# Attention scores of a batch: 16 heads x 100 queries as 13 row tiles of up to 128

## The diff under test

A batch's 16 heads x 100 queries are one run of 1600 rows, cut at multiples of 128. Of its four steps the first has four tiles (512 rows), the next two three tiles each (384 rows), and the last three tiles of 128, 128 and 64 (320 rows). The second half of the last three steps holds one tile where it held two. The queries against keys and the context are stored batch by batch (four segments of 100 columns a head, 1600 apart) in place of head by head (400 adjacent columns); the output projection reads such a strided operand, the low part of the queries is written by two instructions in place of one, and the transposed probabilities have two buffers of 512 and 384 columns in place of two of 400.

```diff
+ROWS = HEADS * SEQ
+FIRST_TILE = (0, 4, 7, 10, -(-ROWS // P))
...
+def tiles_of(g):
...
+    return [(i, min(P, ROWS - (FIRST_TILE[g] + i) * P)) for i in range(FIRST_TILE[g + 1] - FIRST_TILE[g])]
...
+def rows_of(g):
+    return slice(FIRST_TILE[g] * P, min(FIRST_TILE[g + 1] * P, ROWS))
...
 def attention0(core, w_ternary, ln_next):
...
-    qp_sum, qp_hi, qp_lo = Steps(core, "qp_sum"), Steps(core, "qp_hi"), Steps(core, "qp_lo")
+    qp_sum, qp_hi, qp_lo = Steps(core, "qp_sum"), Steps(core, "qp_hi"), Steps(core, "qp_lo", per=2)
...
-        qp = core.sb(ctx, "qp", [P, 2, HEADS, CH], F16)
-        cT = core.sb(ctx, "cT", [P, 2, HEADS, CH], F16)
-        pT = core.sb(ctx, "pT", [P, 2, 2, 3, CH], F16)
-        small = core.sb(ctx, "sm0", [SEQ, 3, 3, 4], F32)
+        qp = core.sb(ctx, "qp", [P, 2, CB, ROWS], F16)
+        cT = core.sb(ctx, "cT", [P, 2, CB, ROWS], F16)
+        pT = [core.sb(ctx, f"probsT{p}", [P, 2, 3, widest * P], F16) for p, widest in enumerate((4, 3))]
+        small = core.sb(ctx, "sm0", [P, 3, 3, 4], F32)
...
-        pr = core.sb(ctx, "pr", [P, 3, 4, pad], F32)[0:SEQ, :, :, 0:KEYS]
+        pr = core.sb(ctx, "pr", [P, 3, 4, pad], F32)[:, :, :, 0:KEYS]
...
         def rows_bank(m):
...
+        def width(s):
+            r = rows_of(s % GROUPS)
+            return r.stop - r.start
...
+        def halves(s, e):
+            return tiles_of(s % GROUPS)[2 * e:2 * e + 2]
...
+        def per_head(rows, part, hp):
...
+            return rows[:, part, :, 2 * hp * SEQ:(2 * hp + 2) * SEQ].rearrange("p b (e s) -> p e b s", e=2)
...
+        def banks_of(k):
+            return sbank[:, k:k + 2, 0:CH].rearrange("p e (b s) -> p e b s", b=CB)
         def place_of(c, u):
...
-                    for hh in range(2 * e, 2 * e + 2):
+                    for i, n in halves(s, e):
+                        at = (FIRST_TILE[g] + i) * P
...
-                                sbank[0:SEQ, hh, 0:KEYS], qp[:, a, 4 * g + hh, bi * SEQ:(bi + 1) * SEQ],
+                                sbank[0:n, i, 0:KEYS], qp[:, a, bi, at:at + n],
...
-                    for hh in range(4):
-                        last = nc.tensor.transpose(pb[u][0:KEYT[u], hh * SEQ:(hh + 1) * SEQ],
-                                                   pr[:, s % 3, hh, u * P:u * P + KEYT[u]],
-                                                   core.ident[0:SEQ, 0:SEQ])
+                    for i, n in tiles_of(s % GROUPS):
+                        last = nc.tensor.transpose(pb[u][0:KEYT[u], i * P:i * P + n],
+                                                   pr[0:n, s % 3, i, u * P:u * P + KEYT[u]],
+                                                   core.ident[0:n, 0:n])
...
                 def values(c, s):
...
-                        last = nc.tensor.matmul(ob[1][:, 0:CH], kvp[0:KEYT[u], bi % 2, k, u, :],
-                                                pT[0:KEYT[u], s % 2, a, u, :],
+                        last = nc.tensor.matmul(ob[1][:, 0:width(s)], kvp[0:KEYT[u], bi % 2, k, u, :],
+                                                pT[s % 2][0:KEYT[u], a, u, 0:width(s)],
...
-                        op = nc.tensor.matmul(ob[m % 2][:, 0:CH], w[:, h, f], cT[:, a, h, :],
+                        op = nc.tensor.matmul(ob[m % 2][:, 0:CH], w[:, h, f], cT[:, a, :, h * SEQ:(h + 1) * SEQ],
...
                 def against_hi(c, hp):
...
-                    nc.scalar.activation(qp[:, 0, 2 * hp:2 * hp + 2, :], sbank[:, k:k + 2, 0:CH],
-                                         ACT.Copy, scale=1.0 / QP_DOWN).then_inc(qp_hi.sem, 1)
+                    nc.scalar.activation(per_head(qp, 0, hp), banks_of(k), ACT.Copy, scale=1.0 / QP_DOWN
+                                         ).then_inc(qp_hi.sem, 1)
                 def exps(c, s, e):
...
-                    for hh in range(2 * e, 2 * e + 2):
-                        nc.scalar.activation(pr[:, s % 3, hh, :], sbank[0:SEQ, hh, 0:KEYS], ACT.Exp,
-                                             bias=small[:, s % 3, 0, hh:hh + 1],
-                                             accum_out=small[:, s % 3, 1, hh:hh + 1]).then_inc(powered.sem, 1)
+                    tiles = halves(s, e)
+                    for i, n in tiles:
+                        nc.scalar.activation(pr[0:n, s % 3, i, :], sbank[0:n, i, 0:KEYS], ACT.Exp,
+                                             bias=small[0:n, s % 3, 0, i:i + 1],
+                                             accum_out=small[0:n, s % 3, 1, i:i + 1]
+                                             ).then_inc(powered.sem, 2 // len(tiles))
                 def probs_hi(c, s, u):
...
-                    nc.scalar.activation(pT[0:KEYT[u], s % 2, 0, u, :], pb[u][0:KEYT[u], 0:CH],
-                                         ACT.Copy).then_inc(p_hi.sem, 1)
+                    n = width(s)
+                    nc.scalar.activation(pT[s % 2][0:KEYT[u], 0, u, 0:n], pb[u][0:KEYT[u], 0:n], ACT.Copy
+                                         ).then_inc(p_hi.sem, 1)
                 def context_hi(c, s):
...
-                    nc.scalar.activation(cT[:, 0, 4 * g:4 * g + 4, bi * SEQ:(bi + 1) * SEQ],
-                                         ob[1][:, 0:CH].rearrange("p (h s) -> p h s", h=4), ACT.Copy
+                    nc.scalar.activation(cT[:, 0, bi, rows_of(g)], ob[1][:, 0:width(s)], ACT.Copy
...
                 def copy_out(c, m):
...
             def _(pool):
                 def normalise(c, s):
...
-                    nc.gpsimd.tensor_tensor(pr[:, s % 3], pr[:, s % 3],
-                                            small[:, s % 3, 2, :].unsqueeze(2).to_broadcast([SEQ, 4, KEYS]),
+                    n = len(tiles_of(s % GROUPS))
+                    nc.gpsimd.tensor_tensor(pr[:, s % 3, 0:n], pr[:, s % 3, 0:n],
+                                            small[:, s % 3, 2, 0:n].unsqueeze(2).to_broadcast([P, n, KEYS]),
...
                 def against_lo(c, hp):
...
-                    nc.vector.scalar_tensor_tensor(qp[:, 1, 2 * hp:2 * hp + 2, :], sbank[:, k:k + 2, 0:CH],
-                                                   1.0 / QP_DOWN, qp[:, 0, 2 * hp:2 * hp + 2, :],
-                                                   ALU.mult, ALU.subtract).then_inc(qp_lo.sem, 1)
+                    for e in range(2):
+                        nc.vector.scalar_tensor_tensor(per_head(qp, 1, hp)[:, e], banks_of(k)[:, e], 1.0 / QP_DOWN,
+                                                       per_head(qp, 0, hp)[:, e], ALU.mult, ALU.subtract
+                                                       ).then_inc(qp_lo.sem, 1)
                 def peaks(c, s, e):
...
-                    nc.vector.tensor_reduce(small[:, s % 3, 0, 2 * e:2 * e + 2], sbank[0:SEQ, 2 * e:2 * e + 2, 0:KEYS],
+                    tiles = halves(s, e)
+                    (first, n), last = tiles[0], tiles[-1][0] + 1
+                    nc.vector.tensor_reduce(small[0:n, s % 3, 0, first:last], sbank[0:n, first:last, 0:KEYS],
...
                 def invert(c, s):
...
-                    nc.vector.reciprocal(small[:, s % 3, 2, :], small[:, s % 3, 1, :]).then_inc(inverse.sem, 1)
+                    n = len(tiles_of(s % GROUPS))
+                    nc.vector.reciprocal(small[:, s % 3, 2, 0:n], small[:, s % 3, 1, 0:n]).then_inc(inverse.sem, 1)
                 def probs_lo(c, s, u):
...
-                    nc.vector.tensor_tensor(pT[0:KEYT[u], s % 2, 1, u, :], pb[u][0:KEYT[u], 0:CH],
-                                            pT[0:KEYT[u], s % 2, 0, u, :], ALU.subtract).then_inc(p_free.sem, 1)
+                    n = width(s)
+                    nc.vector.tensor_tensor(pT[s % 2][0:KEYT[u], 1, u, 0:n], pb[u][0:KEYT[u], 0:n],
+                                            pT[s % 2][0:KEYT[u], 0, u, 0:n], ALU.subtract).then_inc(p_free.sem, 1)
                 def context_lo(c, s):
...
-                    nc.vector.tensor_tensor(cT[:, 1, 4 * g:4 * g + 4, bi * SEQ:(bi + 1) * SEQ],
-                                            ob[1][:, 0:CH].rearrange("p (h s) -> p h s", h=4),
-                                            cT[:, 0, 4 * g:4 * g + 4, bi * SEQ:(bi + 1) * SEQ],
+                    nc.vector.tensor_tensor(cT[:, 1, bi, rows_of(g)], ob[1][:, 0:width(s)], cT[:, 0, bi, rows_of(g)],
...
                 def add_rows(c, m):
```

## What the kernel has to compute

```
x = x + _L0_xattn_ref(_layernorm(x), ctx_512, ...)     # x: (16, 100, 512)

q_hk = (hidden_q @ Wq.T).reshape(b, s, H, K)           # H = 16
q_big = jnp.einsum('bshk,hkq->bshq', q_hk, w_kc_q)
kv_rope = kv_c * cos[None] + _rotate_half(kv_c) * sin[None]   # (16, 361, 128)
q_r = jnp.einsum('bshq,hqr->bhsr', q_big, W_qr)
k_r = jnp.einsum('bld,hdr->bhlr', kv_rope, W_kr)
scores = jnp.einsum('bhsr,bhlr->bhsl', q_r, k_r)
attn = jax.nn.softmax(scores, axis=-1)
ctx_c = jnp.einsum('bhsl,bld->bhsd', attn, kv_rope)
ctx_lat = jnp.einsum('bhsd,hkd->bshk', ctx_c, w_kc_kv)
out = ctx_lat.reshape(b, s, H * K) @ Wo.T
```

## The kernel as it stood

| | us |
|---|---|
| median of three runs (1864.16 to 1869.56) | 1867.7 |
| profiled execution, first to last instruction (span) | 1872.1 |
| PE busy over the span | 1619.8 |
| DVE busy over the span | 1206.5 |
| ACT busy over the span | 1058.4 |
| POOL busy over the span | 639.2 |
| steps of this attention, window 140 to 640: POOL tile of probabilities normalised, busy, 64 times | 166.2 |

### One profiled run, no edit

The page is one execution under the profiler, slowest core; times in us unless marked ns, Lnnn a source line. Parts: engine busy times, 40 slices in busy tenths (PEclk is TensorE's granted clock), DMA queues, the critical chain, the costliest instruction groups (busy, mean ns, idle before and its releaser), DMA issues. The chain is left out here.

```text
span 1872.1 us, 36189 instructions
## 1 busy us (share of the span) xinstructions
PE 1619.8 (87%) x12180; PEld 1033.3 (55%) x12199; DVE 1206.5 (64%) x2654; ACT 1058.4 (57%) x2658; POOL 639.2 (34%) x479
## 2 busy tenths in 40 slices
PE   4789999999999879889998787774499999999993
PEld 3556656656656645545554455553356666666661
DVE  4867787787787788687796667755733333333332
ACT  2457747747747737566574776741645555555552
POOL 4614304304304300000000222221067777777772
PEclk8789999999999989999998899775599999999997
DMA  8820120120120149787776001101446655656536
GB/s 264 280 87 9 55 73 10 56 72 9 54 74 9 58 138 335 255 276 224 225 260 234 8 2 37 37 29 43 125 93 133 158 133 139 154 111 154 132 74 222
DMA packets 143335, 226.61 MB, mean 121 GB/s; under 512 B 37857, under 2 KB 93409, under 8 KB 143032
## 3 DMA queue, kind: packets, MB, share of 16 engines
q1 hardware_dynamic: 107160, 195.90, 33.0%
q0 software_dynamic: 29344, 21.29, 7.0%
q10 hardware_dynamic: 6656, 7.11, 1.1%
HBM read 175.00 MB, written 98.80 MB: 146 GB/s over the span
## 5 line engine op out<-in xcount | busy, mean ns | idle before, releaser
L2754 PE MATMUL g_ps<-ring,xT 128*128 x1572 | 300.5, 327 | 1.1 <-issue 1.0
L1021 POOL TENSOR_TENSOR pr<-pr,sm 100x1444 f32<-100x1444 f32 x64 | 166.2, 2597 | 369.8 <-DVE sm L1053 369.8
L2703 POOL DMA_INDIRECT acc<-rows,slot_sources x131 | 207.8, 1586 | 105.4 <-issue 58.5
L2860 DVE SCALAR_TENSOR_TENSOR hf<-sg,g_ps 128x192 f32<-128x192 f32 x131 | 46.4, 354 | 237.0 <-ACT sg L2809 237.0
L2754 PEld LDWEIGHTS g_ps<-ring,xT 128*128 128x128 f16 x1572 | 142.3, 98 | 72.2 <-issue 6.8
L2693 POOL DMA_INDIRECT xg<-xtab,slot_sources x131 | 138.3, 1056 | 82.1 <-issue 78.7
L1048 DVE TENSOR_REDUCE sm<-s_banks 100x2 f32<-100x722 f32 x128 | 115.7, 904 | 76.9 <-PE s_banks L792 76.4
L2776 PE MATMUL d_ps<-ring,hT 128*128 x655 | 162.8, 379 | 0.7 <-ACT hT L2822 0.7
L945 ACT ACTIVATE pr<-s_banks,sm 100x361 f32<-100x361 f32 x256 | 142.2, 567 | 36.6 <-DVE sm L1048 32.5
L792 PE MATMUL s_banks<-kvp,qp 128*100 128x361 f16 x768 | 140.7, 321 | 9.0 <-issue 3.6
L2068 POOL MEMSET zero_row<- 128x544 f32 x1 | 0.6, 556 | 378.8 <-POOLq L1305 378.8
(11 more groups left out here) (325 smaller groups left out, 3857.4 us busy)
## 6 DMA issues: line engine op xcount, KB each, us to landing
split_f<-in_gu SPq DMA_DIRECT2D x64, 384.0 KB, 4.4
split_gu<-split_o SPq DMA_DIRECT2D x64, 384.0 KB, 3.2
ring<-split_gu SPq DMA_DIRECT2D x32, 768.0 KB
head<-in_head SPq DMA_DIRECT2D x16, 864.0 KB, 8.0
tern_w<-in_tern SPq DMA_DIRECT2D x48, 256.0 KB, 3.5
split_f<-in_down SPq DMA_DIRECT2D x32, 384.0 KB, 4.3
split_d<-split_o SPq DMA_DIRECT2D x32, 384.0 KB, 3.7
ring<-split_d SPq DMA_DIRECT2D x32, 256.0 KB
```

Of the source, the lines that this page charges most:

```text
L1021: nc.gpsimd.tensor_tensor(pr[:, s % 3], pr[:, s % 3], small[:, s % 3, 2, :].unsqueeze(2).to_broadcast([SEQ, 4, KEYS]), ALU.mult).then_inc( ...
L2703: nc.gpsimd.indirect_dma_start(out=core.acc[i % NACC][:, :], out_offset=bass.IndirectOffsetOnAxis(ap=core.sources[:, i:i + 1], axis=0), in ...
L2754: last = nc.tensor.matmul(g_ps[i % 2][:, 0:2 * INTER], xT[:, i % 2, a * KT + k, :], ring(i, (2 * k + w) * 2 * INTER, 2 * INTER), start=((k ...
```

## Measured

The edit saved 0.94% of the run time.

The changed kernel takes 1854.56 us (median of four runs, 1848.04 to 1859.01) against 1868.63 us for the kernel before in the same comparison (four runs, 1864.16 to 1870.28): 14.1 us less, a ratio of 0.9906 with a 95% interval of 0.9878 to 0.9934. The forecast was 1839 us, 28.7 us less than the 1867.7 us then on record, with a range that ended at 1851.

The account below looks back on a forecast made before the run. No engine saturated; each 4.59 us attention step bound by a ring through TensorE, ScalarE/VectorE and GpSimd, TensorE close behind. Between 31 us (GpSimd) and 22 us (TensorE), about 29 off 1867.7 gave 1839 us, range 1829 to 1851.

Parts of the forecast that it names:

- the score matmuls that went: TensorE in the attention: 144 of 768 score matmuls go, about 0.15 us each, 22 us in all.
- a ring over GpSimd: Attention step: turn, split, reciprocal, GpSimd normalising, next turn, 4.59 us; GpSimd's 2.60 us falls to 2.11, 0.49 less.
- The sum above its own bound: All 64 attention steps: 31 us if GpSimd alone set the end, 22 us if TensorE did; about 29 taken.
- this stretching: Wide attention steps: splitting 512 columns and normalising four tiles lengthen the step, while TensorE holds narrow ones; no separate size.
- The rival of the prediction: Output projection: 768 matmuls with strided operands grow a third from about 0.17 us, 44 us back, 1882 us; slower overall 0.03.
- The remainder split in two: 32 against-key remainders, 0.98 us each, split into two, costing an estimated 0.1 us each, mostly off the path.
- The transposes: TensorE's turns of the probabilities: columns stay the same in sum, but some transposes go; no separate size.

## Looking back

### Why the prediction was wrong

The direction was right and the main mechanism was there, but half of the forecast gain is missing: 28.7 us were forecast, 14.1 measured (ratio 0.9906, 0.9878 to 0.9934). By the traces the score matmuls that went were worth some 22 us as forecast, together with a wait that shrank alongside; a last tile of 64 rows, and a ring over GpSimd that cost no less than before, took 7.8 of them back.

**What made the kernel faster.** TensorE, with short waits for others, set the pace of the attention's steps, and the change takes 144 of its 768 score matmuls away. At 0.152 us each (six in 1.08 us, less one duration of 0.32, over five) that is 22 us. Two runs bear out its size: with GpSimd's normalisation cut to one tile of a step in both kernels, and the changed kernel's last tile made 128 rows long, the distance between the first and the last normalisation of a chunk of 16 steps ("a chunk" below, for the second to fourth of them), summed over all four, is 253.82 us against 275.89 for the old tiling, 22.1 us less. That this meets 22 so closely is in part luck. In four undisturbed steps the difference is 1.78 us (18.34 to 16.56), of which nine matmuls make 1.37; the rest goes with a wait of TensorE's weight loads for VectorE's split of the probabilities, which stands in 51 of the 64 steps with the old tiling (0.18 us in most) and in 15 with the new. No run took that wait away by itself. A chunk's 36 matmuls make 5.5 us, where the first chunk differs by 4.3 and each of the others by 5.93.

**The step that failed first: which engine sets the end.** The prediction read a step of 4.59 us as a ring over GpSimd (turn, split, reciprocal, 2.60 us of normalising), so that a fall of GpSimd's 2.60 us to 2.11 would shorten it. With GpSimd's 2.60 us cut to 0.79 in the old tiling, such a step still took 4.59 us: TensorE's matmuls followed one another without a gap, held up only by the 0.18 us for VectorE. The ring set the steps of 4.79 us, every second one, by 0.20 us, and lengthened some of up to 5.38 us into which layer-norm work of VectorE falls. What had looked like TensorE idling before a turn, 0.29 us behind GpSimd, was idle time of its weight loads, which run ahead of matmuls that were still busy: those ahead of the turn at 177.45 run to 177.51.

**The sum above its own bound.** It took 31 us "if GpSimd alone set the end" and 22 us "if TensorE did", and settled on 29, between the two. Where two engines alternate in setting the end, relief of the one is capped by the other. To go beyond TensorE's 22 us the ring had to stay under TensorE's shortened step in all steps, and no more could be added than the ring had cost before, 10 us (285.97 us for the four chunks, 275.89 with GpSimd's work cut). The ring in fact gave nothing: normalising nearly nothing makes a chunk 2.45 us shorter in the old tiling (71.95 to 69.50) and 2.60 us in the new one (68.15 to 65.55), so the new tiling pays as much for the ring as the old, though GpSimd has three sixteenths less to do. The steps are no longer alike: in one of four GpSimd still normalises four tiles in 2.60 us, and the splits around it have 512 columns for 400, so that this step takes 4.83 us, longer than either kind of before. With the fourth tile of that step left unnormalised it took 4.45 us, and a chunk 66.98, which is 1.17 of the 2.60 us. The prediction named this stretching, but gave it no price; the short steps, bound by TensorE, could not pay it back.

**The term that was not seen: the ragged tile.** 1600 rows are twelve tiles of 128 and one of 64, and that one is not half as dear. Where 64 and 128 follow one another TensorE does not load the next weights ahead: gaps of up to 0.42 us stand in front of the small tile's weight loads and of 0.29 us behind its score matmuls (with a full tile it is 0.12 us where the 0.42 stand), and six transposes of a step in which it stands took 1.16 us where six full ones took 0.82. At each of eight such changes in four steps the next matmul starts 0.09 to 0.12 us later than beside a full tile, 0.78 us in sum. With the last tile recomputing 64 rows so that it has 128, those six transposes took 0.82 us. A chunk became 1.02 us shorter with the full normalisation (68.15 to 67.13) and 1.98 us with GpSimd out of the way (65.55 to 63.57). The Trainium skill, page "TensorEngine Tiling (Array Packing)", section "Key Properties", says that a change of tiling mode, not just of the tile, drains TensorE. The same page's section "Available Configurations" lists 64 rows and 64 columns as modes of their own. The trace agrees in that the delay stands at the changes: three score matmuls of 64 columns in a row took 0.65 us for 0.62, and what came behind them started 0.57 us after the first in place of 0.46. That an operand of 64 alone puts TensorE into such a mode no run here shows, and no run kept transposes of 64 rows together, so for those it stays open whether it is the change or the small shape by itself.

**The account.** For a chunk of 71.95 us: 5.93 less for TensorE's missing matmuls and the wait that went with them (69.50 to 63.57, ring and ragged tile out of the way), 1.98 back for the ragged tile, 0.15 more for the ring (2.60 less 2.45): 3.80 less, which is 68.15. These are differences between four runs, so their sum comes out by construction. Over four chunks they are 22.1 less, 6.8 and 1.0 back, 14.3 less. How the part that is given back divides depends on the order: with the ring in place the full last tile wins 4.5 us in four chunks, not 6.8, and the ring then costs the new tiling 13.3 us for the old one's 10.1, so 3.3 are the ring's and not 1.0. The prediction's 29 had 7 us of relief by GpSimd where the ring took 1.0 to 3.3 back, and no ragged tile.

**The rival of the prediction,** the output projection's operand in four strided pieces, did not come about: with the new storage alone the kernel took 1873.78 us against 1872.84 (ratio 1.0011, 0.9995 to 1.0027). An output matmul took 336 ns for 333, and the three stretches between chunks grew by 0.5 to 0.7 us each. The remainder split in two cost a little more than the 0.1 us estimated, two of 0.564 us for one of 0.983.

The transposes, of which the prediction expected to save some, saved little: eight with 100 columns took 0.91 us, six with 128 took 0.82.

### What to carry to other kernels

To learn which engine paces a loop, cut the work of the suspected one to near nothing in the kernel at hand: if the step stays, that engine did not set it, and idle time of TensorE's weight loads behind it was slack. Then read the new trace for what waits now, since a third engine can stand close behind, as VectorE did here. Where two engines alternate, start from the smaller of the two gains, not from a point between them, and price every unequal step by itself, because a long one is not repaid by short ones that another engine holds. When rows are cut again to fill 128 partitions, look at what the last, short tile does to TensorE's loading ahead; by the traces computing some rows twice was cheaper here than a tile of 64 (4.5 us over four chunks), though the whole kernel's times, 0.9912 and 0.9906 of the kernel before, do not show it.

### What the runs showed of the hardware that was not expected

A 64-row tile among 128-row tiles costs TensorE more than the same tile filled up with repeated rows: 0.76 us in four steps with GpSimd's work cut to one tile (17.32 to 16.56 us), six transposes 1.16 us for 0.82. The delay stands where the two sizes meet, 0.09 to 0.12 us a change; three score matmuls of 64 columns in a row took 0.65 us, three full ones 0.62.

Loads of 100 score weights took 126 ns each in the trace before and those of 128 take 98 ns after. The Trainium skill, page "TensorE: Matmul & The Clock Gate", section "Weight-path perf modes", says that a faster load is used when there are 128 weights that are not fp32; the trace agrees in direction with 98 ns for 126. It moved nothing that a run here shows, since these loads run under the matmuls before them.
